# Small row operations of a fused graph-attention and ternary-FFN kernel, moved from VectorE to ScalarE

## What was changed

Six kinds of row operations leave VectorE:

- the mean of the third norm (`x1_mean`, xsum to m3neg) becomes the first ScalarE instruction of `square_x1`;
- the sum of squares to the operand of the power, var + eps, becomes a ScalarE instruction behind the squares, with a second one (`pe3`) for the lower bound of the maximum;
- the inner ReLU with its row scale (G1) becomes two ScalarE instructions, `hidden_relu`, ahead of `normalise` in steps with `edge`, behind it in the others;
- the last rounding to q2 (G6) and the scale `rs2` become three ScalarE instructions, `inner_quantise`, behind `evict_uT`;
- 127 and the weights' scales are folded into constants, so that GpSimd's K and the two scaled copies of ws are gone;
- the sign change of the first norm's mean stays on VectorE as a `tensor_reduce` over one element with `negate`.

The maximum is taken of amx / 127^2, and the waits between the engines follow. TensorE's order is as before; it waits for two q2 pieces in place of one. Declarations of buffers and semaphores are left out here.

```diff
--- before.py
+++ after.py
@@ -331,7 +331,7 @@
                     dve.nop(nofuse=True)
                     V.bn_aggr(mv[par][:, j, :], st[par][:, j, :]).then_inc(A_mv, 1)
                 dve.wait_ge(A_mv, 2 * u + 2)
-                V.tensor_scalar(mvn[par][:], mv[par][:, :, 0], -1.0, None, ALU.mult)
+                V.tensor_reduce(mvn[par][:], mv[par][:, :, 0:1], AX.X, ALU.add, negate=True)
                 if k is None:
                     V.tensor_scalar(tR[par][:], mv[par][:, :, 1], 1.0 + EPS, EPS * EPS, ALU.mult, ALU.add).then_inc(R_in, 1)
                 else:
...
@@ -385,11 +385,6 @@
                     V.scalar_tensor_tensor(x1[par][:, j, :], sg[:, j, :], pwo[1 - par][:, j:j + 1], xb[par][:, j, :],
                                            ALU.mult, ALU.add, accum_out=xsum[par][:, j:j + 1]).then_inc(x1_s, 1)
-            def x1_mean(q, par):
-                u = num(q, par)
-                dve.wait_ge(x1_s, 2 * u + 2)
-                V.tensor_scalar(m3neg[par][:], xsum[par][:], -1.0 / D, None, ALU.mult).then_inc(m3neg_s, 1)
-
             def stage_F1(q, par):
                 u = num(q, par)
                 dve.wait_ge(sq3_s, 2 * u + 2)
...
@@ -401,38 +396,33 @@
                     dve.wait_ge(S_mv, 2 * t)
                     last = V.tensor_scalar(pw[par][:, 0:2], mv2[1 - par][:, :, 1], EPS, None, ALU.add)
                 if live(2):
-                    V.tensor_scalar(pw[par][:, 2:4], ss3[par][:], 1.0 / D, EPS, ALU.mult, ALU.add).then_inc(pw_c, 1)
-                    dve.wait_ge(pw_c, t - 1)
-                    last = V.scalar_tensor_tensor(pw[par][:, 4:6], pw[par][:, 2:4], EPS * EPS, amx[:], ALU.mult, ALU.max)
+                    dve.wait_ge(eps_s, t - 1)
+                    dve.wait_ge(amx_s, t - 1)
+                    last = V.scalar_tensor_tensor(pw[par][:, 4:6], amx[:], 1.0 / 127.0 ** 2, pe3[par][:], ALU.mult, ALU.max)
                 if live(1) or live(2):
                     last.then_inc(pw_s, 1)
             def stage_G(q, par, n):
                 u = num(q, par)
-                if n == 1:
-                    dve.wait_ge(up_s, u + 1)
-                    dve.wait_ge(rs1_s, u + 1)
-                else:
-                    dve.wait_ge(G_c, 5 * u + n - 1)
-                if n == 1:
-                    V.scalar_tensor_tensor(h1[:], SMQ[:, 0:2 * FF].rearrange("p (j f) -> p j f", j=2), 0.0,
-                                           bc_last(rs1[par], FF), ALU.max, ALU.mult).then_inc(G_c, 1)
-                elif n == 2:
-                    V.tensor_scalar(h3[:], h1[:], wsu127[:, 0:1], 127.0, ALU.mult, ALU.min).then_inc(G_c, 1)
+                if n == 2:
+                    dve.wait_ge(h1_s, 2 * u + 2)
+                    at_least(dve, q2_s, 2 * u)
+                    V.tensor_scalar(h3[:], h1[:], ws[:, 0:1], 127.0, ALU.mult, ALU.min).then_inc(G_c, 1)
                 elif n == 3:
+                    dve.wait_ge(G_c, 4 * u + 1)
                     V.tensor_reduce(hmx[:], h3[:], AX.X, ALU.max).then_inc(G_c, 1)
                 elif n == 4:
-                    V.tensor_scalar(hmc[:], hmx[:], EPS, None, ALU.max).then_inc(G_c, 1)
-                elif n == 5:
-                    V.tensor_scalar(rs2[par][:], hmc[:], wsd127[:], None, ALU.mult)
+                    dve.wait_ge(G_c, 4 * u + 2)
+                    at_least(dve, rs2_s, u)
+                    V.tensor_scalar(hmc[:], hmx[:], EPS, 1.0 / 127.0, ALU.max, ALU.mult).then_inc(G_c, 1)
+                else:
+                    dve.wait_ge(G_c, 4 * u + 3)
                     V.reciprocal(hinv[:], hmc[:]).then_inc(G_c, 1)
-                else:
-                    at_least(dve, q2_pe, u)
-                    V.scalar_tensor_tensor(q2[:], bc_last(hinv, FF), 127.0, h3[:], ALU.mult, ALU.mult).then_inc(q2_s, 1)
             def stage_H(q, par):
                 u = num(q, par)
                 at_least(dve, odone[par], 32 * q)
+                dve.wait_ge(rs2_s, u + 1)
                 for j in range(2):
                     dve.wait_ge(dn_s, 2 * u + 1 + j)
                     V.scalar_tensor_tensor(res[par][:, j, :], FB[j][:], rs2[par][:, j:j + 1], x1[par][:, j, :],
...
@@ -461,13 +451,11 @@
                 gap("A")
                 run(2, stage_E)
                 run(1, hidden_low)
-                run(2, x1_mean)
                 gap("E")
-                for n in range(1, 6):
+                for n in range(2, 6):
                     run(3, stage_G, n)
                 gap("G6")
                 gap("G7")
-                run(3, stage_G, 6)
                 run(1, stats_s)
                 run(2, stage_F1)
                 run(1, aggregate_s)
...
@@ -536,6 +524,8 @@
             V.memset(dstrow_i[:, E + 1:], -1).then_inc(set_v, 1)
             V.memset(ones[:], 1.0)
             V.memset(neghalf[:], -0.5)
+            V.memset(eps_c[:, 0:1], EPS)
+            V.memset(eps_c[:, 1:2], EPS ** 3 / 127.0 ** 2)
             for t in pw:
                 V.memset(t[:], 1.0)
             V.memset(mx[:, 0:1], 0.0)
...
@@ -570,9 +560,7 @@
                 V.tensor_scalar(ws[:, 0:1], SMQ[:, 0:1], 1.0 / (FF * D), EPS, ALU.mult, ALU.max)
                 V.tensor_scalar(ws[:, 1:2], SMQ[:, 1:2], 1.0 / (FF * D), EPS, ALU.mult, ALU.max).then_inc(set_v, 1)
                 dve.wait_ge(set_v, 11)
-                V.reciprocal(wsr[:], ws[:])
-                V.tensor_scalar(wsu127[:], ws[:, 0:1], 1.0 / 127.0, None, ALU.mult)
-                V.tensor_scalar(wsd127[:], ws[:, 1:2], 1.0 / 127.0, None, ALU.mult).then_inc(set_v, 1)
+                V.reciprocal(wsr[:], ws[:]).then_inc(set_v, 1)
                 dve.wait_ge(set_v, 12)
                 wdf = wd_raw[:].rearrange("p k f -> p (k f)")
                 V.tensor_scalar(wu_t, wu_raw, wsr[0:FF, 0:1], MAGIC, ALU.mult, ALU.add)
...
@@ -635,7 +623,7 @@
                 at_least(act, xq_pe, u)
                 for j in range(2):
                     A.activation(qi[:, j, :], x1[par][:, j, :], ACT.Identity, bias=Kb[par][:, j:j + 1],
-                                 scale=K[par][:, j:j + 1]).then_inc(qm_s, 1)
+                                 scale=pwo[par][:, 4 + j:5 + j]).then_inc(qm_s, 1)
             def evict_xqT(q, par):
                 u = num(q, par)
...
@@ -645,11 +633,19 @@
             def square_x1(q, par):
                 u = num(q, par)
+                act.wait_ge(x1_s, 2 * u + 2)
+                at_least(act, K_s, u - 1)
+                A.activation(m3neg[par][:], xsum[par][:], ACT.Copy, scale=-1.0 / D).then_inc(m3neg_s, 1)
+                at_least(act, amx_s, u)
                 act.wait_ge(m3neg_s, u + 1)
-                at_least(act, amx_s, u)
                 for j in range(2):
                     A.activation(sq[:, j, :], x1[par][:, j, :], ACT.Square, bias=m3neg[par][:, j:j + 1],
                                  accum_out=ss3[par][:, j:j + 1]).then_inc(sq3_s, 1)
+                act.wait_ge(sq3_s, 2 * u + 2)
+                at_least(act, rs1_s, u - 1)
+                A.activation(pw[par][:, 2:4], ss3[par][:], ACT.Identity, bias=eps_c[:, 0:1], scale=1.0 / D)
+                A.activation(pe3[par][:], ss3[par][:], ACT.Identity, bias=eps_c[:, 1:2],
+                             scale=EPS * EPS / (D * 127.0 ** 2)).then_inc(eps_s, 1)
             def evict_uT(q, par):
                 u = num(q, par)
...
@@ -658,6 +654,24 @@
                     act.wait_ge(xt_pe, 2 * u + 1 + k // 2)
                     A.activation(uT[:, k, :], TP[k // 2][:, (k % 2) * ROWS:(k % 2 + 1) * ROWS], ACT.Identity,
                                  bias=bln1_col[:, k:k + 1], scale=g1_col[:, k:k + 1]).then_inc(uT_s, 1)
+
+            def hidden_relu(q, par):
+                u = num(q, par)
+                act.wait_ge(up_s, u + 1)
+                act.wait_ge(rs1_s, u + 1)
+                at_least(act, G_c, 4 * u - 3)
+                for j in range(2):
+                    A.activation(h1[:, j, :], SMQ[:, j * FF:(j + 1) * FF], ACT.Relu,
+                                 scale=rs1[par][:, j:j + 1]).then_inc(h1_s, 1)
+
+            def inner_quantise(q, par):
+                u = num(q, par)
+                act.wait_ge(G_c, 4 * u + 4)
+                at_least(act, q2_pe, u)
+                for j in range(2):
+                    A.activation(q2[:, j, :], h3[:, j, :], ACT.Copy, scale=hinv[:, j:j + 1]).then_inc(q2_s, 1)
+                at_least(act, res_s, 2 * (u - 1))
+                A.activation(rs2[par][:], hmc[:], ACT.Copy, scale=ws[:, 1:2]).then_inc(rs2_s, 1)
             def evict_q2T(q, par):
                 act.wait_ge(q2_pe, num(q, par) + 1)
...
@@ -680,13 +694,18 @@
                 run(1, relu)
                 gap("relu")
                 run(3, evict_xqT)
+                if edge:
+                    run(3, hidden_relu)
                 run(0, normalise, edge)
+                if not edge:
+                    run(3, hidden_relu)
                 gap("xn")
                 run(2, square_x1)
                 gap("um")
                 gap("sq3")
```

(20 more changed lines are left out.)

## The computation

```python
def _layernorm(x, axis=-1, eps=1e-05): return (x - mean(x)) / sqrt(var(x) + eps)

def _bitlinear(x, w):                       # EPS = 1e-5
    w_scale = clip(mean(abs(w)), EPS, None)
    w_eff = clip(round(w / w_scale), -1, 1) * w_scale
    x_scale = 127.0 / clip(max(abs(x), axis=-1), EPS, None)
    x_eff = clip(round(x * x_scale), -128.0, 127.0) / x_scale
    return einsum('bsi,oi->bso', x_eff, w_eff)

def _L0_gnn_ref(h, src, dst, ...):          # DK = 64, 8 heads
    e = einsum('ehd,ehd->eh', k[src], q[dst]) / sqrt(DK)
    attn = softmax of e over the edges of one dst
    a = segment_sum(attn * v[src], dst)
    x = LN(h + a @ Wo) * ln1_g + ln1_b
    f = relu(x @ W1 + b1) @ W2 + b2
    return LN(x + f) * ln2_g + ln2_b

def _L0_ffn_ref(x, w_up, w_down):
    h = relu(_bitlinear(x, w_up))
    h = clip(round(h), -128.0, 127.0)
    return _bitlinear(h, w_down)

x = x + _L0_gnn_ref(_layernorm(x), src, dst, ...)
x = x + _L0_ffn_ref(_layernorm(x), w_up, w_down)
```

## Baseline

| | |
|---|---|
| median of 3 runs | 724.55 us (724.22 to 725.35) |
| profiled execution, its own time | 726.71 us |
| its span, first to last instruction | 724.9 us |
| PE (TensorE) busy | 607.8 us (84%), 3238 matmuls |
| DVE (VectorE) busy | 609.3 us (84%), 1619 instructions |
| ACT (ScalarE) busy | 436.0 us (60%), 803 instructions |
| POOL (GpSimd) busy | 516.3 us (71%), 645 instructions |
| chain that ended last, by engine | PE 39%, DVE 26%, issue 17%, ACT 8%, POOL 6% |
| mean granted TensorE clock | 0.916 of full speed |

### One profiled run, no edit

How to read it: one execution, slowest core, us unless ns; L and a number is a source line. 1 busy time by engine, 2 the same in 40 slices (tenths; PEclk the granted TensorE clock), 3 DMA queues, 4 the chain that set the end, 5 groups by cost and what they waited for, 6 DMA issues and landing times.

```text
span 724.9 us, 11801 instructions
## 1 busy us (share of the span) xinstructions
PE 607.8 (84%) x3238; PEld 438.3 (60%) x3238; DVE 609.3 (84%) x1619; ACT 436.0 (60%) x803; POOL 516.3 (71%) x645
## 2 busy tenths in 40 slices
PE   1599999988898989889889899889569999999520
PEld 0487776766676767668667777667345555555410
DVE  5635799799898998998998998988988999999861
ACT  0216585675775775875865856856566576675630
POOL 7236877778788787787787788686767777777541
PEclk9999998998998998998989989989779999999765
DMA  7313223132132132132232231113133323332111
GB/s 218 102 56 94 66 58 96 58 95 82 59 103 73 60 102 74 58 105 72 89 114 72 76 113 58 58 60 116 60 116 126 137 90 123 116 126 76 59 39 42
DMA packets 27048, 63.33 MB, mean 87 GB/s; under 512 B 6589, under 2 KB 11845, under 8 KB 26958
## 3 DMA queue, kind: packets, MB, share of 16 engines
q0 software_dynamic: 16640, 51.96, 22.5%
q1 hardware_dynamic: 10358, 10.84, 4.7%
HBM read 37.02 MB, written 21.01 MB: 80 GB/s over the span
## 4 chain that ended last, share of the span: by engine, by line
PE 39%; DVE 26%; issue 17%; ACT 8%; POOL 6%; DVEq 1%; DMA 1%; ACTq 0%; POOLq 0%
PE bank L1088 21%; PE bank L1011 4%; PE bank L993 4%; DVE sb L385 4%; DVE sb L438 3%; DVE sb L375 3%; ACT sb L644 2%; DVE sb L351 2%; DVE sb L361 2%; PE bank L1119 2%; PE bank L1031 2%; PE bank L1106 1%; ACT sb L699 1%; PE bank L1020 1%; DVE sb L528 1%
## 5 line engine op out<-in xcount | busy, mean ns | idle before, releaser
L1088 PE MATMUL bank<-sb 128*128 128x256 f32 x640 | 158.8, 406 | 0.7 <-ACT sb L704 0.7
L1088 PEld LDWEIGHTS bank<-sb 128*128 128x128 f32 x640 | 128.1, 205 | 21.2 <-ACT sb L704 1.1
L839 POOL DMA_INDIRECT sb<-in_x_dram,sb x80 | 88.5, 1106 | 29.4 <-issue 26.0
L848 POOL DMA_INDIRECT out_dram<-sb x80 | 83.3, 1042 | 33.2 <-issue 22.8
L809 POOL TENSOR_TENSOR sb<-sb 128x1024 f32<-128x1024 f32 x40 | 94.3, 2357 | 9.1 <-DVE sb L375 9.1
L637 ACT ACTIVATE sb<-sb 128x512 int16<-128x512 f32 x80 | 60.7, 805 | 64.0 <-POOL sb L825 64.0
L659 ACT ACTIVATE sb<-bank,sb 128x256 f32<-128x256 f32 x160 | 77.1, 562 | 23.1 <-PE bank L993 22.8
L1011 PE MATMUL bank<-sb 128*96 128x256 f32 x320 | 84.3, 409 | 0.7 <-issue 0.7
L814 POOL TENSOR_TENSOR sb<-sb 128x6 f32<-128x6 f32 x41 | 57.1, 1392 | 34.2 <-DVE sb L406 33.9
L438 DVE SCALAR_TENSOR_TENSOR sb<-bank,sb 128x512 f32<-128x512 f32 x80 | 55.9, 739 | 23.3 <-PE bank L1020 23.2
L1106 PE MATMUL bank<-sb 128*128 128x256 f32 x320 | 73.9, 384 | 0.0
(11 more groups left out here) (188 smaller groups left out, 1241.2 us busy)
## 6 DMA issues: line engine op xcount, KB each, us to landing
sb<-sb SPq DMA_DIRECT2D x10, 512.0 KB, 3.3
sb<-in_x_dram,sb POOLq DMA_INDIRECT x120, 3.6
out_dram<-sb POOLq DMA_INDIRECT x80, 3.0
sb<-in_L_gnn_Wk_dram SPq DMA_DIRECT2D x1, 1024.0 KB, 5.7
sb<-in_L_gnn_Wq_dram SPq DMA_DIRECT2D x1, 1024.0 KB, 8.9
sb<-in_L_gnn_Wv_dram SPq DMA_DIRECT2D x1, 1024.0 KB, 6.3
sb<-in_L_gnn_Wo_dram SPq DMA_DIRECT2D x1, 1024.0 KB, 5.5
sb<-in_dst_dram SPq DMA_DIRECT2D x1, 390.6 KB
```

The lines of the kernel that those rows point to most:

```text
L839: G.indirect_dma_start(xin[par][:, j, :], None, x[:, :], bass.IndirectOffsetOnAxis(ap=rows_i[:, 2 * u + j:2 * u + j + 1], axis=0)).then_in ...
L848: G.indirect_dma_start(out[:, :], bass.IndirectOffsetOnAxis(ap=sct_i[:, 2 * u + j:2 * u + j + 1], axis=0), res[par][:, j, :], None, bounds ...
L1088: last = T.matmul(EB[m % 2][:, side * ROWS:(side + 1) * ROWS], w[:, k, m * P:(m + 1) * P], hT[:, side, k, :], start=(k == 0), stop=(k == K ...
```

## On the chip

New time over old: 1.0187, so slower.

The changed kernel takes 738.84 us (median of 4 runs, 735.36 to 742.49); before, 724.38 us (4 runs, 720.93 to 725.35). The ratio is 1.0187, with a 95% interval of 1.0147 to 1.0226: slower, though whether by more than 2% is not settled. The profiled execution after took 735.36 us, the fastest of its four, and the one before 726.71 us, so the two traces show 8.7 us of the 14.5 us between the medians.

A forecast was written before the change was run, and what follows sets the result against it. It took TensorE and VectorE as nearly full in both stretches, with edge steps delayed through ScalarE's order. From 724.38 us, +15 us in ten edge steps and +1 us net in the first stretch gave 740 us, between 721 and 757.

The forecast's parts named there:

- +15 us in the edge steps: Ten steps where units with edges run, each predicted 1.5 us longer because ScalarE's delay returns every step: +15 us.
- +1 us in the first stretch: First 420 us: 5 to 10 us of TensorE idle time regained, nearly offset by the rounding waiting for evictions; net +1 us.
- The ReLU makes the normalisation 2.4 us later in an edge step: Edge steps: normalisation, behind the ReLU that needs the up product, begins about 584.65 instead of 582.26, 2.4 us later.
- five small operations: ScalarE's mean, two sums and two rounding pieces, before the quantised hidden rows can be turned: estimated 1.2 us in all.
- 1.5 us a step is left: Edge steps: 2.4 us delay plus 1.2 us new ScalarE work less 2.1 us slack leaves 1.5 us, returning each step.
- VectorE's relief: First stretch: VectorE's lighter work may give back 5 to 10 us of TensorE's 33 idle us.
- the later rounding: First stretch: rounding now waits for the evictions; in one step of three little TensorE work covers that; net with relief +1 us.
- VectorE gains 1.3 us a step by busy time: VectorE loses five row operations and gets a cheaper sign change: 1.3 us busy, near 1 us of its 12.9 us step.
- The way to the other side: Edge steps settle in another order, swallowing ScalarE's delay; first stretch gains 0.3 us in 30 steps: 716 us; faster 0.2.

## Looking back

### Why the time was near the forecast, and its parts were not

The kernel became slower, 738.84 us against 724.38 us, because two of the moved operations stand at places in ScalarE's order where they hold up TensorE. The inner rounding stands behind four evictions, and in one step of three also behind the eviction of a long edge product; with the same instructions but the rounding one place earlier the kernel took 721.54 us, 17.3 us less. The inner ReLU stands ahead of the normalisation in the steps with edges; with it behind, the kernel took 731.54 us, 7.3 us less. With the ReLU behind and the rounding back on VectorE it took 712.04 us, less than the kernel before (ratio 0.9846, 0.9775 to 0.9916). So the ReLU's place and the rounding's move lost 26.8 us together, and what is left of the change gains 12 to 14 us. No run had both places mended with the rounding on ScalarE.

The forecast was 740 us, between 721 and 757, and slower with a chance of 0.76. The direction and the total held. The split did not: it was +15 us in the edge steps and +1 us in the first stretch, and the profiled executions show +6.0 us from unit 26 on, where the edge steps are, and +4.9 us in the 26 steps ahead of it (the other 5.8 us of the medians' difference lie between executions, and no pair of traces places them). That a first term more than twice too large and a second one too small came out within 2 us of the median is in good part luck.

- **The ReLU makes the normalisation 2.4 us later in an edge step.** Right. Before, it began 1.89 us ahead of the end of the up product; after, 0.48 us behind it, a shift of 2.37 us.
- **Of that and of five small operations, 1.5 us a step is left.** Too much; this is the step of the sum that failed in the edge steps. The edge step grew by 0.87 us, from 12.94 to 13.81 us. The sum was taken over ScalarE (2.4 us later, plus 1.2 us of new work, less a wait of 2.1 us), but the step is set by TensorE. There, 1.22 us of other matmuls stood between the up product and the transposes before, and the transposes began 2.05 us behind it after: 0.83 us. The five small operations cost nothing there, since in the step looked at the rounding ended at 594.68 us and TensorE was at its 3.6 us output product until 594.88 us. The kernel before with the ReLU's move alone had the whole of the longer step, 13.79 us; with the mean and the sums back on VectorE it was also 13.79 us. Ten steps at 0.87 us would be 8.7 us; in the profiled executions nine steps grew by 7.7 us in all, and the step ahead of them and the last three became 1.7 us shorter.
- **In the first stretch VectorE's relief gives back 5 to 10 us of TensorE's idle time, and the later rounding takes nearly as much in one step of three, +1 us.** Both terms failed, in size and in part in mechanism. The delay was named, but it came in every step and not in one of three: about 1.19, 1.54 and 1.34 us in turn, 35.2 us of TensorE's waits. The long edge product did not cover it, as in one step of three ScalarE stood for that product (1.63 to 4.20 us), to evict it, before it came to the rounding. It cost 18.9 us: with the rounding back on VectorE the 26 steps took 426.8 us, against 445.6 us, and TensorE stood for 42.3 us, against 60.9 us, at the same granted clock of 0.96. The relief is 440.7 - 426.8 = 13.9 us, and it was not idle time given back: TensorE stood for 43.8 us in the kernel before and for 42.3 us with the rounding back. The other 12.4 us are the same matmuls taking 384.5 us in place of 396.8 us, at a mean granted clock of 0.96 in place of 0.92. The forecast had no term for the clock. So the balance was +4.9 us only because two large terms stood against each other.
- **VectorE gains 1.3 us a step by busy time, near 1 us on its path.** Measured by busy time: 40.1 us in 40 units, 1.0 us. In the edge steps it was worth nothing that can be seen: with the ReLU behind the normalisation and VectorE lighter the step was 12.89 us, against 12.94 us. There VectorE and TensorE were equally long before (busy for 99.7 and 98.9 us of 103.5), and TensorE's row stayed.
- **The way to the other side**, ScalarE's delay swallowed in the edge steps and 0.3 us gained in each of 30 steps, 716 us, did not come. With the rounding on VectorE and the ReLU behind the normalisation the kernel took 712.04 us, but by other steps: 0.5 us gained in each of the first 26, nearly all of it at the clock.

That an instruction's place counts for this much follows from ScalarE's order: the reciprocal was ready at 245.07 us, the rounding ran at 248.34 us, and everything that ScalarE did between was work that the rounding did not need. The Trainium skill says in "TensorE: Matmul & The Clock Gate", in the section "Architectural detail: the array is 16× 32×32, not 1× 128×128", that the queues of ScalarE and VectorE are strictly first in, first out. By that page the wait for the up product had to hold the normalisation too, and the trace agrees: 2.06 us of standing still ahead of the ReLU, with the normalisation right behind it, and 4.20 us ahead of the edge product's eviction, with the rounding right behind it though its operand had been ready for 7.1 us.

### What to carry to other kernels

When work moves to an engine with idle time, ask for each piece what stands ahead of it in that engine's order and what that waits for, when its own operand is ready, and what it makes wait behind it: here places alone were worth 17.3 and 7.3 us with the same instructions. A long product on TensorE does not cover a late small operation if the engine must evict that product first. Charge a delay against the slack of the engine that sets the step (TensorE's matmuls between the up product and the transposes), not against the idle time of the engine that got the work. Where two engines are equally long, as in the edge steps at 12.9 us, lightening one of them gave nothing, and a new delay on the other (0.83 us) cost in full (0.87 us). And split a gain into idle time, busy time and granted clock before naming its cause: the 13.9 us that looked like VectorE's relief were 1.5 us of idle time and 12.4 us of the same matmuls at a higher clock.

### What was not expected of the hardware

The same small row operations cost ScalarE more than VectorE. VectorE's rounding of both halves was one instruction of 0.22 us; on ScalarE it is two, one for each half's own scale. From the changed kernel's trace (duration in ns min/median/max):

```profile
L672 ACT ACTIVATE sb<-sb x80: 303/318/333, 108.3 to 718.6; 128x32 int16<-128x32 int16 x80
```

In all, 40.1 us left VectorE, some of them by the sign change's new form, and 63.2 us arrived on ScalarE. The Trainium skill names a fixed cost per instruction in "VectorE: DVE Perf Modes", in the section "The TRN2 errata — SBUF-src ops pay a fixed extra latency per instruction", with a larger fixed part for ScalarE (224 cycles) than for VectorE (58 cycles). The trace agrees in the direction: 32 columns took 318 ns on ScalarE, against 224 ns for 64 columns on VectorE. The two pieces overlap, and the pair took 0.53 us.

VectorE's sign change of two means took 168 to 1615 ns as a `tensor_scalar` (21.2 us in 40 times), and 154 to 156 ns as a `tensor_reduce` with `negate` (6.2 us). The traces show what the long ones did. Before, 20 of the 40 ran beside GpSimd's addition of 128 x 1024 elements (L809, 2.36 us); these took 543 to 1615 ns, and each ended within 40 ns of that addition's end. The 20 that did not took 168 to 171 ns. One of the long ones:

```profile
369.85 2.37 POOL L809 TENSOR_TENSOR sb<-sb 128x1024 f32<-128x1024 f32 x1
370.62 1.61 DVE L334 TENSOR_SCALAR sb<-sb 128x2 f32<-128x2 f32 x1
```

After, 13 of the 40 ran beside the same addition as a `tensor_reduce` and took 154 to 156 ns as all others. In three steps the next `tensor_scalar` (L336) stood for the addition instead, up to 1452 ns. No run took the new form alone, so what it is worth in the kernel's time is open.

The granted TensorE clock rose with the change. Its mean over an execution was 0.912 to 0.928 in the 33 executions of the kernel before that stand beside the runs, 0.937 to 0.946 in the four of the changed kernel, 0.928 to 0.935 in the ten with the ReLU's move alone, and 0.939 to 0.948 in the seven with the rounding back on VectorE. Over the first 26 steps TensorE was busy for 90% of the time both before (0.92) and with the rounding back (0.96). What in the change raised the clock is open.
